# Scores of the second attention in pairs of heads: both banks awaited at once, four products, then two masks

## The chip, the cores and the metric

The kernel runs on one core of a Trainium2 chip. The metric is the device time of one execution, in microseconds. A core has four engines that compute, each with its own instruction queue worked off in order: TensorE (PE in the profile, its weight loads PEld), VectorE (DVE), ScalarE (ACT) and GpSimd (POOL). SyncE (SP) starts the transfers. The engines tell each other of finished work through semaphores.

## The reference, cut to what matters

The input is 16 sequences (batches below) of 512 tokens with 256 channels. Two blocks follow each other: a first attention with 16 heads of 16 channels, and a second block with an attention of 16 heads of 64 channels, then a mixture of experts. The change concerns the second attention:

```python
att = jnp.einsum('bhqd,bhkd->bhqk', q, k) / jnp.sqrt(jnp.float32(D))
mask = jnp.tril(jnp.ones((t, t), dtype=bool))
att = jnp.where(mask, att, jnp.float32(-jnp.inf))
att = jax.nn.softmax(att, axis=-1)
y = jnp.einsum('bhqk,bhkd->bhqd', att, v)
```

Its keys are shared by all heads (a latent part of 32 and a rotated part of 32 channels, the weights of the latent part being folded into the queries), so all heads multiply with the same two key tensors.

## The kernel before, in words

The 16 batches run one after the other. In each, TensorE does the first attention, the projections, the second attention, and the experts.

**Groups and units.** Both attentions take the heads in 4 groups of 4, and in each group the 512 query tokens in 4 tiles of 128, in the order 0, 1, 2, 3. One tile of one group is a unit; a batch's attention has 16 units (`UNITS`), and "unit 2 of a group" below is the one with query tile 2. Tile j needs the keys up to (j + 1) * 128, so units 0 to 3 have 128, 256, 384 and 512 columns of scores. In the second attention the products are never narrower than 256 columns (`m` in line 655).

**One unit, engine by engine.** TensorE makes the scores of the four heads, head q in PSUM bank q (`score`, lines 645 to 660). In the second attention a head takes three matmuls: the rounded keys `khh` (line 657), the rest `kll` (line 658), both with the head's queries as weights, in fp32r (fp32 in the profile's rows), and the mask (line 659), a bf16 matmul of 128 columns with the identity as weights that adds -1e30 above the diagonal of the last 128 columns. The mask ends the accumulation and raises `s_psum`. VectorE takes each head's negated row maximum (`maxima`, line 1192), ScalarE the exponential with its row sum (`exps`, line 953) into `prob`, raising `prob_ready` for each head. TensorE then transposes `prob` in blocks of 128 columns, four heads a block (`transpose_prob`, line 670, into bank 4 or 5), the blocks are copied to `probt` by VectorE (line 1200) or ScalarE (`copy_block`, shown at line 898 with all of ScalarE's copies), and TensorE multiplies them with the values into bank 6 (`weigh_values`, line 681). A group has ten blocks, numbered 0 to 9: unit 0 has block 0, unit 1 blocks 1 and 2, unit 2 blocks 3, 4 and 5, unit 3 blocks 6 to 9. Blocks 2, 5 and 8 are copied by ScalarE, the others by VectorE. Two banks serve all blocks, so the transposes of block n wait for the copy of block n - 2 (line 668).

**The order on TensorE** (`attend`, lines 693 to 717). For unit u it makes the scores of unit u + 1 first, then a first part of the transposes of unit u (`EARLY`: 1, 0, 1 or 2 blocks for tiles 0 to 3), the weighting of the values of unit u - 1, and the rest of the transposes of u. At a new group the transposed row sums come after the weighting (line 690). So the scores of unit 3 are followed by block 3, the weighting of unit 1, blocks 4 and 5, and the scores of the next group's unit 0. The scores of a unit use the banks of the unit before, so each head waits for the exponential of the same head of the unit before (line 651). The scores of unit 0 of the batch's second attention are made outside `attend` (line 837), before the last transposes of the queries (`transpose_q`, line 769).

**The order on VectorE** (`attend` there): the four maxima of unit u, then the copies of unit u - 1, and after the first unit of a new group the normalisation of the last group's output. **On ScalarE** (lines 973 to 992): the exponentials of heads 0 and 1 of unit u; in the second unit of groups 1 to 3 the copy of the last group's output from bank 6 (`copy_out`, line 967), which waits for the last weighting of that group; the exponentials of heads 2 and 3; then its copies of unit u - 1. GpSimd spreads the reciprocal row sums and SyncE moves only input and output; neither stands near the change.

Of the kernel before, what the change touches and what calls it, by code (L numbers as in the profile page):

```python
# [30 lines left out]
P = 128  # L31
NB, L, C = 16, 512, 256
NT = L // P
KC = C // P
H = 16
D = C // H
HP = 32
G = 4
NG = H // G
M = 1  # L40
NM = G // M
# [8 lines left out]
UNITS = NG * NT  # L50
# [23 lines left out]
def tile_of(u):  # L74
    return ORDER[u % NT]
# [24 lines left out]
def _build(nc, ctx, dram):  # L100
# [4 lines left out]
    def at(name, shape, dt, offset):  # L105
        return nc.alloc_sbuf_tensor_at(name, shape, dt, offset=offset)
# [7 lines left out]
    def new(name, shape, dt):  # L114
        x = at(name, shape, dt, place[0])
        place[0] += size(shape, dt)
        return x
# [12 lines left out]
    ident16 = new("ident16", [P, P], BF16)  # L130
    mask16 = new("mask16", [P, P], BF16)
# [53 lines left out]
    qkt = new("qkt", [SD, 2 * H, L], BF16)  # L185
    qt = at("qt", [P, H, L], F32R, region_q)
# [23 lines left out]
    khh = new("khh", [P, L], F32R)  # L210
    kll = new("kll", [P, L], F32R)
# [27 lines left out]
    bank = [scores[:, i] for i in range(4)]  # L239
    bank += [ctx.enter_context(nc.psum_tensor(f"bank{i}", [P, 512], F32))[:, :] for i in range(4, 8)]  # L240

    def sem(name):
        return ctx.enter_context(nc.semaphore(name))
# [59 lines left out]
    s_psum = Signal(sem("s_psum"), 2 * NM * UNITS)  # L303
    negmax_ready = Signal(sem("negmax_ready"), 2 * NM * UNITS)
    prob_ready = Signal(sem("prob_ready"), 2 * G * UNITS)
# [255 lines left out]
    def _(pe):  # L561
        mm = nc.tensor.matmul
# [7 lines left out]
        for g in range(NG):  # L570
            for q in range(G):
                h = g * G + q
# [15 lines left out]
        def transpose_first(b):  # L588
            for t in range(NT):
                pe.wait_ge(xn0_ready.sem, xn0_ready.at(b, t + 1))  # L590
                for k in range(KC):
                    ins = nc.tensor.transpose(bank[TOKEN_BANK + k][:, t * P:(t + 1) * P], xn0[:, t, k * P:(k + 1) * P], ident[:, :])
                    if t == NT - 1:
                        ins.then_inc(xt0_psum.sem, 1)
# [35 lines left out]
        def transpose_quad(b, n):  # L630
# [11 lines left out]
                                          stk[:, t % 2, quad * 8 + i].rearrange("p s d -> p (s d)"), ident16[:, :])  # L642
            ins.then_inc(stackt_psum.sem, 1)

        def score(b, a, u, part):
            g, j = u // NT, tile_of(u)
            n = (j + 1) * P
            for q in range(M * part, M * part + M):
                h = g * G + q
                if u > 0:  # L650
                    pe.wait_ge(prob_ready.sem, prob_ready.at(b, (a * UNITS + u - 1) * G + q + 1))
                if a == 0:
                    mm(bank[q][:, 0:n], qkt[:, h, j * P:(j + 1) * P], qkt[:, H + h, 0:n], start=True, stop=False)  # L653
                else:
                    m = max(n, 2 * P)
                    tok = qt[:, h, j * P:(j + 1) * P]
                    mm(bank[q][:, 0:m], tok, khh[:, 0:m], start=True, stop=False)  # L657
                    mm(bank[q][:, 0:m], tok, kll[:, 0:m], start=False, stop=False)  # L658
                ins = mm(bank[q][:, n - P:n], ident16[:, :], mask16[:, :], start=False, stop=True)  # L659
            ins.then_inc(s_psum.sem, 1)  # L660

        def transpose_prob(b, a, u, blocks):
            if 0 in blocks:
                pe.wait_ge(prob_ready.sem, prob_ready.at(b, (a * UNITS + u + 1) * G))
            for i in blocks:
                n = first_block(u) + i
                if n >= 2:
                    pe.wait_ge(*block_copied(b, a, n - 2))
                for q in range(G):
                    ins = nc.tensor.transpose(bank[4 + n % 2][:, q * P:(q + 1) * P], prob[:, u % 2, q, i * P:(i + 1) * P], ident[:, :])  # L670
                ins.then_inc(probt_psum.sem, 1)
# [21 lines left out]
        def attend(b, a, last):  # L693
            if a == 0 and b == 0:
                for part in range(NM):
                    score(b, a, 0, part)
            for u in range(UNITS):
                if u + 1 < UNITS:
                    for part in range(NM):
                        score(b, a, u + 1, part)  # L700
                if u == 0:
                    if a == 0:
                        pe.wait_ge(down_added.sem, down_added.at(b, 0))
                        pe.wait_ge(stackt_act.sem, stackt_act.at(b, 4 * NT))
                    else:
                        pe.wait_ge(qt_act.sem, qt_act.at(b, 2 * NT))
                        pe.wait_ge(qt_dve.sem, qt_dve.at(b, 2 * NT))
                        pe.wait_ge(vb_ready.sem, vb_ready.at(b, 1))
                early = EARLY[tile_of(u)]
                transpose_prob(b, a, u, range(early))  # L710
                if u > 0:
                    weigh_values(b, a, u - 1)
                    if u % NT == 0:
                        transpose_sums(b, a, u // NT - 1)
                transpose_prob(b, a, u, range(early, tile_of(u) + 1))
            transpose_sums(b, a, NG - 1)
            weigh_values(b, a, UNITS - 1)

            project_out(b, a, range(NG - 2))
            if a == 1 and not last:  # L720
                transpose_first(b + 1)
            project_out(b, a, range(NG - 2, NG))
# [87 lines left out]
        def sequence(b, last):  # L810
            if b == 0:
                pe.wait_ge(stackt_act.sem, stackt_act.at(b, 4 * NT))
            attend(b, 0, last)

            keep_busy(8, 6)
            transpose_tokens(b, 1, (0, 1))
            keep_busy(2, 6)
            hi_split(b, 1, 1)
            for n in range(2 * NT):
                project_q(b, n)  # L820
                if n == 0:
                    transpose_tokens(b, 1, (2, 3))
                if n == KV_STEP:
                    project_kv(b)
                if n > 1:
                    transpose_q(b, n - 2)
                if n == KV_STEP + 3:
                    pe.wait_ge(kv_copied.sem, kv_copied.at(b, 1))
                    settle(pe, pe_passed)
                    for t in range(NT):  # L830
                        ins = nc.tensor.transpose(bank[6][:, t * R:(t + 1) * R], kf[0:R, t * P:(t + 1) * P], ident[0:R, 0:R])
                    ins.then_inc(vb_psum.sem, 1)
            pe.wait_ge(kll_ready.sem, kll_ready.at(b, 1))
            pe.wait_ge(nope_ready.sem, nope_ready.at(b, 2 * NT))
            pe.wait_ge(rot_ready.sem, rot_ready.at(b, 2 * NT))
            for part in range(NM):
                score(b, 1, 0, part)
            transpose_q(b, 2 * NT - 2)
            transpose_q(b, 2 * NT - 1)
            attend(b, 1, last)  # L840

            if not last:
                for t in range(2):
                    project_qk(b + 1, t)
                    project_v(b + 1, t)
            transpose_tokens(b, 2)
            hi_split(b, 2)

            for m, (x_, w_) in enumerate(TERMS):
                if m == 2:  # L850
                    lo_split(b, 2)
                for k in range(KC):
                    ins = mm(bank[3][0:E, :], wgate[:, w_, k], XT[x_][:, k], start=m == 0 and k == 0, stop=m == 2 and k == KC - 1)
            ins.then_inc(gatet_psum.sem, 1)
            gate_up(b, 0, (0,))
            pe.wait_ge(gatet_copied.sem, gatet_copied.at(b, 1))
            settle(pe, pe_passed)
            for t in range(NT):
                ins = nc.tensor.transpose(bank[2][:, t * E:(t + 1) * E], lgt[0:E, t * P:(t + 1) * P], ident[0:E, 0:E])
            ins.then_inc(gate_psum.sem, 1)  # L860
            gate_up(b, 0, (1,))
            for e in range(NE + 1):
                if not last:
                    if e in PROJECT_AT:
                        project_qk(b + 1, PROJECT_AT[e])
                        project_v(b + 1, PROJECT_AT[e])
                    for n in QUADS_AT.get(e, ()):
                        transpose_quad(b + 1, n)
                if 1 <= e < NE:
                    spread_comb(b, e)  # L870
                if e + 1 < NE:
                    gate_up(b, e + 1)
                if e == NE and not last:
                    pe.wait_ge(hid_ready.sem, hid_ready.at(b, NE))
                    for part in range(NM):
                        score(b + 1, 0, 0, part)
                if e == 0:
                    transpose_comb(b)
                else:
                    down(b, e - 1)  # L880
# [595 lines left out]
```

## Time and profile before

| | |
|---|---|
| median of 3 runs | 3699.68 us (3697.11 to 3701.78) |
| the profiled execution | 3699.16 us, its span on the core 3697.5 us |
| TensorE busy | 3354.6 us, 91% of the span |
| VectorE busy | 2763.8 us, 75% |
| ScalarE busy | 2406.8 us, 65% |
| granted TensorE clock, mean over the span | 0.993 of full speed |

Busy time is the union of an engine's records. Matmuls overlap in the pipeline and the ends of their records are modelled, so a busy TensorE can hide short waits; the starts are what its stretches are measured by. Times in the rows are microseconds from the start of the span.

### The profile page before, as it was taken

What the parts mean: (1) busy time and instruction counts of PE and PEld (TensorE: products, weight loads), DVE (VectorE), ACT (ScalarE), POOL (GpSimd) and SP (SyncE); (2) the same over time, 40 slices, a digit from 0 to 9 for tenths busy, and PEclk for the clock granted to TensorE, in tenths of its full rate; (3) what the DMA queues carried; (4) which work ended last, traced back from release to release, by engine and by line L of the source; (5) the groups of instructions that cost most, each with busy time, mean ns of one, the idle gap of its engine ahead of it and who ended that gap; (6) DMA issues with size and microseconds to landing.
All of it is one profiled execution on the core that took longest, in us unless ns stands there. A gap on an engine that the chain in (4) does not pass through costs nothing.

```text
span 3697.5 us, 82731 instructions
## 1 busy us (share of the span) xinstructions
PE 3354.6 (91%) x31744; PEld 2632.8 (71%) x31744; DVE 2763.8 (75%) x5950; ACT 2406.8 (65%) x6426; POOL 1085.9 (29%) x778
## 2 busy tenths in 40 slices
PE   2599999999999999999999999999999999999998
PEld 2477677776767777677776767777677776767776
DVE  3676877878777776877778777777877778777775
ACT  1666667666676766667666676766667666676764
POOL 0424222242412424222242412424222242412420
PEclk9799999999999999999999999999999999999999
DMA  3000000000000000000000000000000000000000
GB/s 80 1 7 1 13 2 7 7 7 7 1 13 2 7 7 1 13 1 7 7 7 7 1 13 2 7 7 1 13 2 7 7 7 7 2 13 2 7 2 7
DMA packets 33766, 28.95 MB, mean 8 GB/s; under 512 B 8864, under 2 KB 33312, under 8 KB 33376
## 3 DMA queue, kind: packets, MB, share of 16 engines
q1 hardware_dynamic: 33376, 23.68, 2.2%
q8 instruction: 253, 4.15, 0.5%
q14 instruction: 137, 1.12, 0.1%
HBM read 15.28 MB, written 8.39 MB: 6 GB/s over the span
## 4 chain that ended last, share of the span: by engine, by line
PE 71%; ACT 14%; DVE 10%; issue 3%; POOL 1%; SPq 1%; DMA 0%; ACTq 0%; POOLq 0%; DVEq 0%
PE bank L670 14%; PE scores L782 11%; PE bank L681 8%; ACT prob L953 6%; PE scores L657 5%; PE bank L806 5%; PE scores L733 4%; PE scores L658 4%; PE scores L756 3%; PE bank L617 3%; PE bank L641 3%; PE scores L659 3%; DVE negmax L1192 2%; ACT qkt L898 2%; PE scores L653 1%
## 5 line engine op out<-in xcount | busy, mean ns | idle before, releaser
L953 ACT ACTIVATE prob<-scores,negmax 128x128 f32<-128x128 f32 (+3 forms) x2048 | 1057.8, 535 | 186.3 <-DVE negmax L1192 180.6
L1192 DVE TENSOR_REDUCE negmax<-scores 128x1 f32<-128x128 f32 (+3 forms) x2048 | 872.6, 481 | 56.9 <-PE scores L659 42.4
L670 PE MATMUL bank<-ident,prob 128*128 128x128 f32 x5120 | 725.6, 279 | 50.6 <-DVE probt L1200 43.6
L1200 DVE COPY probt<-bank 128x512 f32<-128x512 f32 x896 | 596.1, 683 | 171.0 <-PE bank L670 165.3
L670 PEld LDWEIGHTS bank<-ident,prob 128*128 128x128 f32 x5120 | 544.1, 141 | 163.6 <-issue 66.6
L659 PE MATMUL scores<-mask,ident 128*128 128x128 bf16 x2048 | 438.1, 225 | 0.0
L953 ACT ACTIVATION_READ_ACCUMULATOR prob<-scores,negmax 128x1 f32 x2048 | 436.1, 213 | 0.0
L657 PE MATMUL scores<-khh,qt 128*128 128x256 f32 (+2 forms) x1024 | 416.3, 407 | 13.3 <-POOL kll L545 13.3
L486 POOL TENSOR_TENSOR otl<-onm,oth 128x512 fp32r<-128x512 f32 x96 | 122.6, 1277 | 888.8 <-ACT oth L898 888.8
L497 POOL TENSOR_TENSOR rq<-ssq,expo 128x32 f32<-128x32 f32 x64 | 359.9, 5632 | 39.6 <-DVE ssq L1163 39.6
L481 POOL COPY rexp<-rsum 128x512 f32<-128x512 f32 x128 | 78.0, 610 | 981.8 <-DVE rsum L1204 981.8
L898 ACT ACTIVATE probt<-bank 128x512 f32<-128x512 f32 x384 | 232.8, 606 | 198.8 <-PE bank L670 198.8
L782 PE MATMUL scores<-xth,wgu 128*128 128x512 f32 x1152 | 335.9, 413 | 0.0
L658 PE MATMUL scores<-kll,qt 128*128 128x256 f32 (+2 forms) x1024 | 331.4, 324 | 0.0
L659 PEld LDWEIGHTS scores<-mask,ident 128*128 128x128 bf16 x2048 | 199.5, 97 | 135.8 <-issue 110.5
L653 PE MATMUL scores<-qkt 96*128 96x128 bf16 (+3 forms) x1024 | 261.1, 304 | 29.3 <-ACT prob L953 6.6
L898 ACT ACTIVATE qkt<-bank 96x1024 bf16<-96x1024 bf16 x256 | 243.7, 1015 | 66.5 <-PE bank L641 66.5
L782 PEld LDWEIGHTS scores<-xth,wgu 128*128 128x128 f32 x1152 | 215.6, 189 | 41.8 <-issue 0.3
L641 PE MATMUL bank<-ident,stk 128*128 128x128 bf16 x2048 | 146.8, 224 | 87.1 <-ACT qkt L898 59.2
L657 PEld LDWEIGHTS scores<-khh,qt 128*128 128x128 f32 x1024 | 203.1, 198 | 18.8 <-POOL kll L545 17.1
L806 PE MATMUL bank<-wd,hidh 128*128 128x256 f32 x1152 | 211.5, 283 | 1.8 <-DVE hidl L1378 1.8
L1373 DVE TENSOR_TENSOR sg<-scores,sg 128x512 f32<-128x512 f32 x144 | 99.1, 688 | 134.0 <-ACT sg L1049 134.0
(187 smaller groups left out, 6654.6 us busy)
## 6 DMA issues: line engine op xcount, KB each, us to landing
x_in<-in_x_rows SPq DMA_DIRECT2D x16, 512.0 KB, 3.8
out_rows<-x SPq DMA_DIRECT2D x16, 512.0 KB, 2.9
r_gu<-in_wg SPq DMA_DIRECT2D x2, 512.0 KB, 5.0
r_gu<-in_wu SPq DMA_DIRECT2D x2, 512.0 KB, 5.7
r_d<-in_wd SPq DMA_DIRECT2D x1, 1024.0 KB, 7.1
r_wqt<-in_wq_nope_t SPq DMA_DIRECT2D x1, 512.0 KB, 6.7
r_wqr<-in_wq SPq DMA_DIRECT2D x2, 256.0 KB, 8.3
r_wob<-in_wo SPq DMA_DIRECT2D x1, 512.0 KB, 5.3
```

Source lines behind the costliest of these rows:

```text
L497: nc.gpsimd.tensor_tensor(rq[:, s], ssq[:, s], expo[:, 0:1].to_broadcast([P, 2 * H]), ALU.pow).then_inc(rq_ready.sem, 1)
L653: mm(bank[q][:, 0:n], qkt[:, h, j * P:(j + 1) * P], qkt[:, H + h, 0:n], start=True, stop=False)
L657: mm(bank[q][:, 0:m], tok, khh[:, 0:m], start=True, stop=False)
L658: mm(bank[q][:, 0:m], tok, kll[:, 0:m], start=False, stop=False)
L659: ins = mm(bank[q][:, n - P:n], ident16[:, :], mask16[:, :], start=False, stop=True)
L670: ins = nc.tensor.transpose(bank[4 + n % 2][:, q * P:(q + 1) * P], prob[:, u % 2, q, i * P:(i + 1) * P], ident[:, :])
L782: ins = mm(bank[2 * s + w][:, :], wgu[:, w_, e, k, w * I:(w + 1) * I], XT[x_][:, k], start=m == 0 and k == 0, stop=m == 2 and k == KC - 1)
L806: ins = mm(bank[4 + t // 2][:, (t % 2) * C:(t % 2 + 1) * C], (hidh, hidl)[x_][:, s, t * P:(t + 1) * P], wd[:, w_, e], start=e == 0 and m = ...
L898: return nc.scalar.activation(out, in_, ACT.Copy, **k)
L953: nc.scalar.activation(prob[:, u % 2, q, 0:n], bank[q][:, 0:n], ACT.Exp, bias=negmax[:, a, u, q:q + 1], accum_out=sums[:, a, u, q:q + 1]). ...
L1192: nc.vector.tensor_reduce(negmax[:, a, u, M * part:M * part + M], scores[:, M * part:M * part + M, 0:n], axis=AX.X, op=ALU.max, negate=Tru ...
L1200: nc.vector.tensor_copy(probt[:, u % 2, i], bank[4 + n % 2][:, :]).then_inc(probt_dve.sem, 1)
```

## The change

The scores of the second attention are made for two heads at a time. `score_pair` waits once, for the exponential of the later head of the pair in the unit before, which frees both banks; then it issues the four products of both heads, then the two masks, each of which raises `s_psum` as before. The matmuls themselves, their number and their operands are the same. The first attention goes on as before with `score`.

```diff
+        def score_unit(b, a, u):
+            if a == 0:
+                for part in range(NM):
+                    score(b, a, u, part)
+            else:
+                for pair in range(G // 2):
+                    score_pair(b, u, (2 * pair, 2 * pair + 1))
+
+        def score_pair(b, u, pair):
+            g, j = u // NT, tile_of(u)
+            n = (j + 1) * P
+            m = max(n, 2 * P)
+            if u > 0:
+                pe.wait_ge(prob_ready.sem, prob_ready.at(b, (UNITS + u - 1) * G + pair[1] + 1))
+            for q in pair:
+                tok = qt[:, g * G + q, j * P:(j + 1) * P]
+                mm(bank[q][:, 0:m], tok, khh[:, 0:m], start=True, stop=False)
+                mm(bank[q][:, 0:m], tok, kll[:, 0:m], start=False, stop=False)
+            for q in pair:
+                mm(bank[q][:, n - P:n], ident16[:, :], mask16[:, :], start=False, stop=True).then_inc(s_psum.sem, 1)
+
         def score(b, a, u, part):
...
-                if a == 0:
-                    mm(bank[q][:, 0:n], qkt[:, h, j * P:(j + 1) * P], qkt[:, H + h, 0:n], start=True, stop=False)
-                else:
-                    m = max(n, 2 * P)
-                    tok = qt[:, h, j * P:(j + 1) * P]
-                    mm(bank[q][:, 0:m], tok, khh[:, 0:m], start=True, stop=False)
-                    mm(bank[q][:, 0:m], tok, kll[:, 0:m], start=False, stop=False)
+                mm(bank[q][:, 0:n], qkt[:, h, j * P:(j + 1) * P], qkt[:, H + h, 0:n], start=True, stop=False)
                 ins = mm(bank[q][:, n - P:n], ident16[:, :], mask16[:, :], start=False, stop=True)
             ins.then_inc(s_psum.sem, 1)
...
                 if u + 1 < UNITS:
-                    for part in range(NM):
-                        score(b, a, u + 1, part)
+                    score_unit(b, a, u + 1)
...
-            for part in range(NM):
-                score(b, 1, 0, part)
+            score_unit(b, 1, 0)
```

## Rows read from the trace of the kernel before

**Rows 1.** The page: the span, and busy time, share and instructions of each engine.
```profile
span 3697.5 us, 82731 instructions
PE 3354.6 (91%) x31744; PEld 2632.8 (71%) x31744; DVE 2763.8 (75%) x5950; ACT 2406.8 (65%) x6426; POOL 1085.9 (29%) x778
```

**Rows 2.** Windows, one group, batch 7: length, busy time by engine, clock, DMA share, GB/s.
```profile
1600.70:1615.84 15.14, 15.14 (x173) 11.67 (x174) 12.23 (x26) 11.31 (x37) 1.89 (x2) 1.00 0.01 2
```

**Rows 3.** Timeline, weight loads, the same group: start, us, instruction, shapes, [idle before].
```profile
1604.90 0.19 PEld L657 LDWEIGHTS scores<-khh,qt 128*128 128x128 f32 x1
...
1606.32 0.20 PEld L657 LDWEIGHTS scores<-khh,qt 128*128 128x128 f32 x1
...
1608.70 0.10 PEld L659 LDWEIGHTS scores<-mask,ident 128*128 128x128 bf16 x1 [0.27 <-issue]
...
1608.83 0.19 PEld L658 LDWEIGHTS scores<-kll,qt 128*128 128x128 f32 x1
...
1612.11 0.42 PEld L670 LDWEIGHTS bank<-ident,prob 128*128 128x128 f32 x4
```

**Rows 4.** Timeline, VectorE, the same group.
```profile
1601.76 0.69 DVE L1200 COPY probt<-bank 128x512 f32<-128x512 f32 x1 [0.96 <-PE bank L670]
1602.37 1.40 DVE L1192 TENSOR_REDUCE negmax<-scores 128x1 f32<-128x256 f32 x4
...
1608.98 2.48 DVE L1192 TENSOR_REDUCE negmax<-scores 128x1 f32<-128x512 f32 x4 [0.28 <-PE scores L659]
1611.38 0.68 DVE L1200 COPY probt<-bank 128x512 f32<-128x512 f32 x1
```

**Rows 5.** Timeline, ScalarE, the same group.
```profile
1604.65 0.60 ACT L898 ACTIVATE osb<-bank 128x512 f32<-128x512 f32 x1 [0.81 <-PE bank L681]
...
1605.94 0.21 ACT L953 ACTIVATION_READ_ACCUMULATOR prob<-scores,negmax 128x1 f32 x1
...
1614.79 0.19 ACT L953 ACTIVATION_READ_ACCUMULATOR prob<-scores,negmax 128x1 f32 x1
```

**Rows 6.** Timeline, TensorE: products with new weights each (experts); bf16 matmuls (first attention).
```profile
1661.58 0.39 PE L806 MATMUL bank<-wd,hidh 128*128 128x256 f32 x2
...
1661.92 0.39 PE L806 MATMUL bank<-wd,hidh 128*128 128x256 f32 x2
...
1713.53 0.22 PE L653 MATMUL scores<-qkt 96*128 96x128 bf16 x1
...
1713.94 0.22 PE L659 MATMUL scores<-mask,ident 128*128 128x128 bf16 x1
```

**Rows 7.** Line 659, weight loads: idle time before them, with no releaser, and how often.
```profile
  issue: 110.5, 512
```

**Rows 8.** Timeline, TensorE, the group of rows 2.
```profile
1601.48 0.36 PE L657 MATMUL scores<-khh,qt 128*128 128x256 f32 x1
...
1609.06 0.40 PE L658 MATMUL scores<-kll,qt 128*128 128x512 f32 x1
1609.30 0.23 PE L659 MATMUL scores<-mask,ident 128*128 128x128 bf16 x1
```

**Rows 9.** Timelines of TensorE, ScalarE and the weight loads, group 0 of that batch.
```profile
1572.25 0.66 PE L769 MATMUL bank<-ident,stq 128*128 128x128 f32 x4 [1.55 <-ACT qt L898]
...
1574.82 0.20 ACT L953 ACTIVATION_READ_ACCUMULATOR prob<-scores,negmax 128x1 f32 x1
...
1575.72 0.21 ACT L953 ACTIVATION_READ_ACCUMULATOR prob<-scores,negmax 128x1 f32 x1
...
1576.04 0.20 PEld L657 LDWEIGHTS scores<-khh,qt 128*128 128x128 f32 x1
```

**Rows 10.** Timelines of the weight loads and ScalarE, end of group 3 of that batch.
```profile
1627.25 0.42 PEld L670 LDWEIGHTS bank<-ident,prob 128*128 128x128 f32 x4
...
1627.94 0.60 ACT L898 ACTIVATE probt<-bank 128x512 f32<-128x512 f32 x1 [0.25 <-PE bank L670]
...
1628.69 0.47 PEld L670 LDWEIGHTS bank<-ident,prob 128*128 128x128 f32 x4
```

## The prediction

> **What bounds the kernel now.** I read the page first: TensorE is busy for 91% of the span and is the only engine near it [rows 1]. The share is an average, so next I took one group of the second attention, the fifteen microseconds between the same point of two groups, in the view of windows: TensorE 15.14 of 15.14 us, VectorE 12.23, ScalarE 11.31, at the full granted clock, 2.4 GHz [rows 2]. By that alone any TensorE time saved is time saved. What the reader should see next is that this is not so: in the timelines two points of a group are already held by another engine, with no visible gap, because TensorE's records overlap.
>
> The first point is the last transposed block of unit 2 (block 5 of the group). Its weight load starts at 1612.11 [rows 3]. It needs the copy of block 3, since both use one bank; VectorE starts that copy at 1611.38 and takes 0.68, so it ends at 1612.06, 0.05 before the load [rows 4]. VectorE could not start it sooner: its queue runs the four maxima of unit 3 first, 2.48 us from 1608.98, after 0.28 idle for the first mask of unit 3 [rows 4]. So the chain first mask of unit 3, four maxima, copy of block 3, transposes of block 5 has no slack, and TensorE is just on time.
>
> The second point is unit 2's scores, the heads of which wait one by one for unit 1's exponentials. ScalarE runs two of these, then the copy of the group's output (1604.65, after 0.81 idle for TensorE), then the other two; the last ends at 1605.94 + 0.21 = 1606.15 [rows 5]. Unit 2's fourth head is loaded at 1606.32 [rows 3], 0.17 later: just covered.
>
> **The change, part by part.**
>
> *What TensorE saves.* A mask costs the time from the end of the second product's stream, where the mask's weights are loaded, to the next first product's stream. That stream begins when its own weights are in, which is when the load after them (the second product's) starts: 1608.70 to 1608.83, 0.13 us [rows 3]. Most of it is the next product's float32 load, which a short mask can't hide. In a pair two masks follow each other, and bf16 matmuls with 128 columns and new weights each follow at 0.06 (seven steps from 1713.53 to 1713.94) [rows 6]. Between the two heads the loads hide behind streams, as where three products with new weights take 0.34 [rows 6]. So a pair's masks cost 0.06 + 0.13 = 0.19 where two cost 0.26: 0.07 saved a pair, 0.14 a unit. No row has two masks in a row, so I bound it: nothing saved, if the second mask costs its 0.13 too, and 0.13, if it costs nothing. I take 0.07, since the bf16 run is the same kind of instruction.
>
> The loading of the masks' weights was preceded by idle time 512 times, 110.5 us in all [rows 7]: it begins only when the product before it is through, which the heads of 384 and 512 columns show. A pair has one such place, not two.
>
> The Trainium skill, TensorE: Matmul & The Clock Gate, Back-to-back issue gap, speaks against the change: it gives about 81 ns for each load and matmul of 128 columns in a sustained stream. By it the second mask would cost 0.02 more and the sum below would come out about 5 us higher, an estimate from that page. The trace disagrees: 0.06 in the run of bf16 matmuls [rows 6].
>
> *What comes later.* The first mask of a pair now stands behind two more products. In unit 3 a product streams 512 columns in 0.24 (1609.06 to 1609.30) [rows 8], the other one in 0.23 (1608.83 to 1609.06) [rows 3, 8], so the first mask is 0.47 later. VectorE already idles for it, and behind its waiting maximum stand the other three and the copies of blocks 3 and 4; all move by 0.47, and so do block 5's transposes. TensorE reaches them 0.14 sooner and waits about 0.6. From the start of unit 3's scores to block 5: +0.47, with the unit's own saving swallowed.
>
> In the narrower units the first mask is late by less and has cover. Unit 1's maxima start at 1602.37, behind VectorE's copy of 1601.76 [rows 4], and that copy hides the shift but for hundredths. Unit 0's last exponential ends at 1614.79 + 0.19 = 1614.98 [rows 5], and the scores that need it begin one period after 1601.48 [rows 8], at 1616.62. If those covers went, each unit would cost up to two streams of 256 columns, half of 0.47. Units 0 and 1 so keep their 0.14 each.
>
> *One wait for both banks.* Unit 2 starts at 1604.90 [rows 3]; its heads take (1606.32 - 1604.90)/3 = 0.47 to 0.48 each, so a pair takes 0.89. The first pair is through at 1605.79. The second now needs the last exponential: 1606.15 and 0.05 for the signal, 1606.20. TensorE waits 0.41; behind the wait stand all its later matmuls, first the weighting of values. The pair ends at 1607.09, where the fourth head ended at 1606.32 + 0.48 = 1606.80: +0.29. It can't move forward: the output copy before these exponentials waits for TensorE itself.
>
> That holds for groups 1 to 3. Group 0 has no output copy, but less lead. Its unit 2 needs unit 1's second exponential, 1574.82 + 0.20, so starts at 1575.07; that pair ends at 1575.96, the fourth exponential at 1575.72 + 0.21 releases the second pair at 1575.98, which ends at 1576.87. Before, the fourth head was loaded at 1576.04 and ended at 1576.52 [rows 9]: +0.35. The savings of units 0 and 1 of this group are hidden: TensorE waits 1.55 for ScalarE's copy in between [rows 9], and then for these exponentials.
>
> In the last group no scores stand between unit 2's and unit 3's transposes. Block 5, loaded at 1627.25, is copied by ScalarE from 1627.94 (0.60 us), and block 7, loaded at 1628.69, needs that copy [rows 10]. With 0.47 more the copy runs from 1628.41 to 1629.01 and block 7 loads at 1629.06: +0.37 in place of 0.47.
>
> *The sum.* Group 0: 0.35 + 0.47 = 0.82. Groups 1 and 2: -0.14 - 0.14 + 0.29 + 0.47 = 0.48 each. Group 3: 0.38. Together 2.16 us a batch, and 16 batches make 34.6 us. The profiled execution took 3699.16 us (span 3697.5), 0.5 below the median of the three runs shown, so 3733.8; I say 3734. The first attention, the first scores of each batch (VectorE and ScalarE hold what follows) and all transfers are untouched and cost nothing.
>
> **The rivals.**
>
> *The saving stands, the waits are covered: faster.* For it: TensorE busy without a gap [rows 2]. Fifteen units of 0.14 in 16 batches are 33.6 us, so 3666. It needs 0.61 us of slack (0.47 and 0.14) between the copy of block 3 and block 5's load; that is the point from which it decides, and the rows show 0.05, the signal alone [rows 3, 4]. Chance 0.04.
>
> *Only VectorE's chain holds, unit 2's pairs find their exponentials done: no change.* Then group 0 has -0.14 + 0.47 = 0.33, groups 1 and 2 -0.42 + 0.47 = 0.05 each, group 3 -0.42 + 0.38 = -0.04: 0.39 a batch, 6.2 us, 3705. For it: 0.17 us of margin on the fourth head today. Against: the pair comes 0.41 too early [rows 3, 5]. Chance 0.06.
>
> *The second mask saves nothing, or the delays reach further: slower still.* Sixteen pairs of a batch carry a saving in my sum (twelve in units 0 and 1, four in the second pairs of unit 2), 256 in all; without it 18 us more, 3752. If the later maxima and exponentials of unit 2 also hold unit 3's second pair, or unit 3's hold the next group's unit 0, 0.1 us each would be 0.1 x 2 x 4 x 16 = 13 us on top. Chance of ending beyond 3752: 0.05.
>
> **How the numbers follow.** The likeliest case, 0.85, is the sum: 3734. Its range comes from the one unknown price: 18 us more where a pair saves nothing, and at 0.13 saved, 0.06 more than taken, 256 pairs give 15 us less, 3719, which I round to 3718 to 3752. The other two cases, 0.10 together, are left out. Counted by 0.2%, about 7 us, which is what a measurement of this kernel can tell from no change: slower 0.90 (the sum and the case beyond it), within it 0.06, faster 0.04.
>
> **What would show it.** Right: a group of the second attention takes about 15.6 us in place of 15.14; VectorE's idle time before unit 3's maxima grows from 0.28 to about 0.75; TensorE shows a gap of about 0.6 before block 5, released by VectorE's copy, and one of about 0.4 before unit 2's second pair, released by ScalarE; the loads before masks idle 256 times, not 512. Wrong: no gap at block 5, for then VectorE's chain had slack I did not see; two masks more than 0.1 apart, for then the saving is smaller; or new gaps in units 0 and 1, for then the covers named above are thinner than I read them.

## The result and the profile after

The changed kernel takes 3734.87 us (median of four runs, 3733.46 to 3736.37), the kernel before 3699.9: a ratio of 1.0095, 95% interval 1.0082 to 1.0108. It is slower by about 35 us, as forecast (3734, in 3718 to 3752). The page shows a span 34.4 longer with the same instructions, and TensorE a little less busy than in [rows 1].

```profile
span 3731.9 us, 82731 instructions
...
PE 3349.9 (90%) x31744; PEld 2655.3 (71%) x31744; DVE 2751.1 (74%) x5950; ACT 2418.1 (65%) x6426; POOL 1085.8 (29%) x778
```

The view of windows for one group of the changed kernel (from the scores of one unit 1 to the next; columns as in [rows 2]): 15.61 us in place of 15.14, with 0.62 us of visible idle time on TensorE that was not there. TensorE has less busy time, 14.99 for 15.14, and the group is longer.

```profile
1600.45:1616.06 15.61, 14.99 (x175) 11.98 (x174) 11.90 (x25) 11.51 (x38) 1.89 (x2) 1.00 0.01 2
```

Where the idle time stands is seen in the timeline of the weight loads of that group (line numbers have moved: 661 and 662 are the products, 664 the masks, 685 the transposes):

```profile
1604.56 0.12 PEld L664 LDWEIGHTS scores<-mask,ident 128*128 128x128 bf16 x2 [0.16 <-issue]
1605.07 0.19 PEld L661 LDWEIGHTS scores<-khh,qt 128*128 128x128 f32 x1 [0.39 <-ACT prob L966]
...
1608.31 0.12 PEld L664 LDWEIGHTS scores<-mask,ident 128*128 128x128 bf16 x2 [0.28 <-issue]
1608.38 0.19 PEld L661 LDWEIGHTS scores<-khh,qt 128*128 128x128 f32 x1
...
1610.66 0.42 PEld L685 LDWEIGHTS bank<-ident,prob 128*128 128x128 f32 x4 [0.20 <-issue]
1611.71 0.42 PEld L685 LDWEIGHTS bank<-ident,prob 128*128 128x128 f32 x4 [0.64 <-DVE probt L1213]
```

Two lines answer to [rows 3]. Unit 2's second pair (1605.07) waits 0.39 for ScalarE, where the fourth head of before was just covered. Block 5 (1611.71) waits 0.64 for VectorE's copy of block 3, where it had no visible wait. VectorE's timeline tells why, beside [rows 4]:

```profile
1608.58 2.48 DVE L1205 TENSOR_REDUCE negmax<-scores 128x1 f32<-128x512 f32 x4 [0.75 <-PE scores L664]
1610.98 1.28 DVE L1213 COPY probt<-bank 128x512 f32<-128x512 f32 x2
```

The four maxima take 2.48 as before, but VectorE now idles 0.75 ahead of them, not 0.28: the first mask came 0.47 later, and everything in VectorE's queue moved by it. ScalarE's last exponential of unit 1 ends at 1604.81 + 0.21 = 1605.02, and the second pair loads 0.05 behind it:

```profile
1604.81 0.21 ACT L966 ACTIVATION_READ_ACCUMULATOR prob<-scores,negmax 128x1 f32 x1
```

The other ends of the second attention answer to [rows 9] and [rows 10]: group 0's unit 2 now waits 0.70 for ScalarE, where the kernel before shows no wait, and at the end of group 3 (unit 3's scores begin at 1638.47) block 5 stands at 1642.91 and block 7 at 1644.26, waiting for ScalarE's copy (weight loads; the last line is the start of the same scores in the kernel before):

```profile
1588.55 0.19 PEld L661 LDWEIGHTS scores<-khh,qt 128*128 128x128 f32 x1 [0.70 <-ACT prob L966]
...
1638.47 0.19 PEld L661 LDWEIGHTS scores<-khh,qt 128*128 128x128 f32 x1
...
1642.91 0.42 PEld L685 LDWEIGHTS bank<-ident,prob 128*128 128x128 f32 x4 [0.64 <-DVE probt L1213]
1643.58 0.42 PEld L685 LDWEIGHTS bank<-ident,prob 128*128 128x128 f32 x4 [0.24 <-ACT prob L966]
1644.26 0.42 PEld L685 LDWEIGHTS bank<-ident,prob 128*128 128x128 f32 x4 [0.26 <-ACT probt L911]
```
```profile
1623.27 0.19 PEld L657 LDWEIGHTS scores<-khh,qt 128*128 128x128 f32 x1
```

The table gives the time from the start of one unit's scores to the next one's, worked out from the starts of the first head's weight load of each unit: medians over the batches, in us (group 2 repeats group 1, and group 3 up to its unit 3). The runs e1 to e11 are told in the next section; e6 repeats the row of e3, e7 that of the kernel before, e9 and e11 that of the changed kernel, all within 0.01.

| kernel | group 0: 0 to 1 | 1 to 2 | 2 to 3 | 3 to 0 | group 1: 0 to 1 | 1 to 2 | 2 to 3 | 3 to 0 |
|---|---|---|---|---|---|---|---|---|
| before | 5.14 | 1.98 | 3.23 | 4.37 | 4.09 | 3.44 | 3.24 | 4.37 |
| changed | 5.15 | 2.44 | 3.12 | 4.83 | 3.95 | 3.30 | 3.52 | 4.83 |
| e1, joint wait alone | 5.14 | 2.44 | 3.22 | 4.37 | 4.09 | 3.44 | 3.59 | 4.37 |
| e2, order alone | 5.14 | 1.98 | 3.22 | 4.83 | 3.95 | 3.30 | 3.17 | 4.83 |
| e3, narrow units | 5.14 | 1.98 | 3.23 | 4.37 | 3.95 | 3.30 | 3.23 | 4.37 |
| e4, copy first | 5.14 | 2.44 | 3.12 | 4.24 | 4.31 | 3.30 | 3.52 | 4.24 |
| e8, own waits, copy first | 5.14 | 1.98 | 3.22 | 4.24 | 4.08 | 3.30 | 3.16 | 4.23 |
| e10, own waits, not unit 3 | 5.15 | 1.98 | 3.22 | 4.37 | 3.95 | 3.30 | 3.16 | 4.37 |

### The profile page after: what moved, and what is told of

It reads as the page before. It is cut to its first block, busy times and chain, and to the rows that moved or that the text cites. A ratio compares the mean times of both kernels' runs of the same rounds, so it can differ in the third digit from the quotient of the medians.

```text
span 3731.9 us, 82731 instructions
## 1 busy us (share of the span) xinstructions
PE 3349.9 (90%) x31744; PEld 2655.3 (71%) x31744; DVE 2751.1 (74%) x5950; ACT 2418.1 (65%) x6426; POOL 1085.8 (29%) x778
## 4 chain that ended last, share of the span: by engine, by line
PE 63%; ACT 15%; DVE 15%; issue 4%; POOL 1%; SPq 1%; DMA 0%; ACTq 0%; POOLq 0%; DVEq 0%
PE bank L685 12%; PE scores L796 11%; ACT prob L966 8%; PE bank L696 7%; DVE negmax L1205 6%; PE bank L820 5%; PE scores L747 4%; PE scores L661 4%; PE scores L662 3%; PE scores L770 3%; PE bank L617 3%; PE bank L641 2%; ACT qkt L911 2%; DVE probt L1213 2%; PE scores L673 1%
## 5 line engine op out<-in xcount | busy, mean ns | idle before, releaser
L685 PE MATMUL bank<-ident,prob 128*128 128x128 f32 x5120 | 745.0, 280 | 70.2 <-DVE probt L1213 62.1
L661 PE MATMUL scores<-khh,qt 128*128 128x256 f32 (+2 forms) x1024 | 368.4, 371 | 28.6 <-ACT prob L966 15.3
L662 PE MATMUL scores<-kll,qt 128*128 128x256 f32 (+2 forms) x1024 | 322.6, 326 | 0.0
L674 PE MATMUL scores<-mask,ident 128*128 128x128 bf16 x1024 | 202.6, 221 | 0.0
L662 PEld LDWEIGHTS scores<-kll,qt 128*128 128x128 f32 x1024 | 197.7, 193 | 5.4
```

## The experiments

**e1, the joint wait alone.** Each head's mask goes back behind its own products.

```diff
             for q in pair:
                 tok = qt[:, g * G + q, j * P:(j + 1) * P]
                 mm(bank[q][:, 0:m], tok, khh[:, 0:m], start=True, stop=False)
                 mm(bank[q][:, 0:m], tok, kll[:, 0:m], start=False, stop=False)
-            for q in pair:
                 mm(bank[q][:, n - P:n], ident16[:, :], mask16[:, :], start=False, stop=True).then_inc(s_psum.sem, 1)
```

> One wait for both banks, but each head's mask straight behind its own products, as before the change. Theory (two separate losses: the joint wait in unit 2, the late first mask in unit 3): no gap before block 5, VectorE idles 0.28 before unit 3's maxima as before; nothing saved on masks. Unit 2's second pair still starts at the last exponential, 0.05 behind it, and then takes 2 x 0.48: +0.36 in groups 1 to 3; group 0 +0.47, as its first pair waits for the second exponential. 1.55 us a batch, 24.8 in 16: about 3725 us. Rival (only the order of the masks costs, the joint wait is covered): 3700 us and no wait inside unit 2.

Measured: 3720.93 us against 3696.77 of the kernel before on that chip, ratio 1.0063 (1.0046 to 1.0080): 24 us, where 24.8 were expected. Weight loads and VectorE, group 2 of a batch:

```profile
1614.52 0.19 PEld L661 LDWEIGHTS scores<-khh,qt 128*128 128x128 f32 x1 [0.27 <-ACT prob L965]
```
```profile
1617.64 2.48 DVE L1204 TENSOR_REDUCE negmax<-scores 128x1 f32<-128x512 f32 x4 [0.28 <-PE scores L663]
```

Unit 2 waits inside for ScalarE and takes 3.59, 0.35 more than before. VectorE's idle time is back at 0.28, and the step from unit 3 to unit 0 at 4.37. The joint wait is a loss by itself, and the late mask has no part in it.

**e2, the order alone.** Each head waits for its own bank, ahead of its own products; the two masks still come last.

```diff
-            if u > 0:
-                pe.wait_ge(prob_ready.sem, prob_ready.at(b, (UNITS + u - 1) * G + pair[1] + 1))
             for q in pair:
+                if u > 0:
+                    pe.wait_ge(prob_ready.sem, prob_ready.at(b, (UNITS + u - 1) * G + q + 1))
```

> Four products, then two masks, but each head waits for its own bank before its own first product. Theory: unit 3's late first mask still costs 0.46 in groups 0 to 2 and 0.32 to 0.37 in group 3; unit 2 no longer loses: about -0.06 in groups 1 to 3, -0.11 in group 0; units 0 and 1 keep -0.14 each. Group 0 +0.36, groups 1 and 2 +0.13 each, group 3 +0.03: 0.65 a batch, 10.4 in 16, about 3710 us, with the gap of 0.6 before block 5 and hardly any in unit 2. Rival (the joint wait is the whole loss): the saving stands alone, 15 units of 0.14, about 3666 us, and no gap before block 5.

Measured: 3714.71 us against 3696.77, ratio 1.0047 (1.0032 to 1.0062): 18 us, not 10. The units did what the theory said: unit 2 takes 3.17, unit 3 still 4.83. Weight loads at block 5, group 2:

```profile
1618.44 0.42 PEld L685 LDWEIGHTS bank<-ident,prob 128*128 128x128 f32 x4 [0.64 <-DVE probt L1213]
```

So the late mask is a loss of its own too. The 8 us too much are not in these steps: in seven batches the granted clock fell to 0.50 behind the first unit (below), and these took 1.23 us more each than the others, from the start of one second attention to the next: 8.6 us.

**e3, narrow units alone.** Pairs, with the joint wait, in units 0 and 1; units 2 and 3 head by head.

```diff
-                for pair in range(G // 2):
-                    score_pair(b, u, (2 * pair, 2 * pair + 1))
+                for heads in (((0, 1), (2, 3)) if tile_of(u) < 2 else ((0,), (1,), (2,), (3,))):
+                    score_pair(b, u, heads)
...
-                pe.wait_ge(prob_ready.sem, prob_ready.at(b, (UNITS + u - 1) * G + pair[1] + 1))
+                pe.wait_ge(prob_ready.sem, prob_ready.at(b, (UNITS + u - 1) * G + pair[-1] + 1))
```

> Pairs with the joint wait in units 0 and 1 only, units 2 and 3 head by head as before the change. Theory: both losses are gone and the narrow units of groups 1 to 3 keep 0.14 each: 6 x 0.14 = 0.86 a batch, 13.8 in 16, about 3686 us, faster than before. Rival (a late first mask costs in the narrow units too, up to two streams of 256 columns, 0.23, against 0.14 saved): about +0.09 x 6 x 16 = 9 us, 3709 us.

Measured: 3692.08 us against 3696.77, ratio 0.9987 (0.9978 to 0.9996): faster, but by 5 us, not 14. The table shows each narrow unit at its -0.14 and nothing given back, so the rival is out. What took two thirds of the gain was again the clock, in seven batches (e6 takes that away).

**e4, VectorE's copy first.** The changed kernel, with the copy of block 3 ahead of the last maximum of unit 3 (the list `mine` of VectorE's blocks is now made ahead of the lines shown).

```diff
                 if u < UNITS and (u > 0 or a == 0 and b == 0):
                     for part in range(NM):
+                        if a == 1 and tile_of(u) == 3 and part == NM - 1:
+                            copy_block(b, a, u - 1, mine.pop(0))
                         maxima(b, a, u, part)
```

> The changed kernel, but VectorE copies block 3 ahead of its last maximum of unit 3, not behind it. Theory (block 5 waits for VectorE's queue of four maxima and a copy): the gap before block 5 goes, unit 3's scores to the next group's unit 0 take about 4.23 us in place of 4.83; in exchange the last exponential of unit 3 ends about 0.6 later and unit 0's second pair waits about 0.4 for it. Net -0.18 in groups 0 to 2, about -0.04 in group 3: -0.58 a batch, -9 us against the changed kernel, about 3726 us. Rival (block 5's late start is due to something else, such as TensorE itself or the banks): the 0.6 stays and the time is 3735 us or more.

Measured: 3719.31 us against 3696.77, ratio 1.0061 (1.0046 to 1.0076), 22.5 above the kernel before, where the changed kernel is 35 above it; 26 were expected. Weight loads, then VectorE, group 1:

```profile
1605.53 0.88 PEld L685 LDWEIGHTS bank<-ident,prob 128*128 128x128 f32 x8 [0.20 <-issue]
...
1607.40 0.19 PEld L661 LDWEIGHTS scores<-khh,qt 128*128 128x128 f32 x1 [0.33 <-ACT prob L966]
```
```profile
1603.45 1.89 DVE L1205 TENSOR_REDUCE negmax<-scores 128x1 f32<-128x512 f32 x3 [0.75 <-PE scores L664]
1605.26 0.68 DVE L1213 COPY probt<-bank 128x512 f32<-128x512 f32 x1
```

Blocks 4 and 5 are now one row of eight transposes without a gap, although VectorE still idles 0.75 for the late mask. So it was VectorE's queue, four maxima and then the copy, that held block 5. The price moved as expected: unit 0's second pair waits 0.33 for the exponential that the copy delayed.

**e6 and e7, the batch's first unit.** e6 is e3 without pairs in it; e7 is the kernel before with pairs in it alone.

```diff
-                for heads in (((0, 1), (2, 3)) if tile_of(u) < 2 else ((0,), (1,), (2,), (3,))):
+                for heads in (((0, 1), (2, 3)) if tile_of(u) < 2 and u > 0 else ((0,), (1,), (2,), (3,))):
...
-                for heads in (((0, 1), (2, 3)) if tile_of(u) < 2 else ((0,), (1,), (2,), (3,))):
+                for heads in (((0, 1), (2, 3)) if u == 0 else ((0,), (1,), (2,), (3,))):
```

> Pairs in units 0 and 1 only, but not in the batch's very first unit, whose scores are made before the last transposes of the queries. In the run with all narrow units paired, the units took the predicted times, and yet the granted clock stood at 0.50 for about 3.4 us in seven batches, just behind TensorE's two idle stretches there, one of 0.18 us that is new and one of 1.55 us that stood there before. Theory (the new idle stretch, which the shortened first unit leaves, brings the clock down): with the first unit head by head again the 0.18 and the low clock go and the whole narrow saving shows, 6 x 0.14 x 16 = 13.8 us below the kernel before, about 3683 us where that one takes 3697. Rival (the low clock is chance, or belongs to the shorter batch): as before, about 5 us below it, 3692 us.

> The kernel before the change with pairs in the batch's first unit alone: 0.14 us of TensorE work less in each batch, where TensorE then waits for ScalarE anyway. Theory (the idle stretch it leaves brings the clock down in some batches): no unit takes less from start to start, the granted clock is 0.50 behind the first unit in several batches, at 0.8 to 1.5 us each: 3 to 10 us slower than before, 3700 to 3707 us where that takes 3697. Rival: 3697 us, no low clock in the second attention but the one of before.

Measured: e6 3685.78 us against 3699.4, ratio 0.9963 (0.9949 to 0.9976), 13.6 below it: the whole of the expected 13.8. Its group takes 14.85 us in the view of windows, TensorE without a gap:

```profile
1583.74:1598.59 14.85, 14.85 (x174) 11.56 (x173) 11.91 (x25) 11.28 (x38) 1.90 (x2) 1.00 0.01 2
```

e7 took 3701.72 against 3699.4, ratio 1.0009 (1.0001 to 1.0018): 2.3 us slower with less TensorE work. The sign is as expected, though the interval begins next to no change, and the size is below the 3 to 10. In the profiled execution two batches met the low clock and took 1.56 us more each than the others, 3.1 together. One of them, windows of e7 behind the first unit (the clock is the number after the busy times):

```profile
1349.00:1350.00 1.00, 0.11 (x1) 0.11 (x2) 0.00 (x0) 1.00 (x4) 0.00 (x0) 1.00 0.00 0
1350.00:1351.00 1.00, 1.00 (x9) 0.92 (x9) 0.42 (x1) 0.32 (x1) 0.00 (x0) 0.93 0.00 0
1351.00:1352.00 1.00, 1.00 (x7) 0.84 (x6) 0.94 (x3) 0.36 (x1) 0.00 (x0) 0.50 0.00 0
1352.00:1353.00 1.00, 1.00 (x7) 0.91 (x7) 0.66 (x2) 1.00 (x6) 0.00 (x0) 0.50 0.00 0
```

**e8, own waits, copy first.** e2 and e4 together, with the first unit head by head.

> Four products and then two masks, but each head waits for its own bank; VectorE copies block 3 ahead of its last maximum of unit 3; the batch's first unit head by head. Theory: both losses of the change are gone and nearly all units keep 0.14: unit 2 about -0.07 in groups 1 to 3 and -0.01 in group 0 as in the run with own waits, unit 3 -0.13 in groups 0 to 2, unit 1 -0.14, unit 0 about -0.07, as its last head meets the exponential that the copy made later. Group 0 -0.15, groups 1 and 2 -0.42 each, group 3 -0.28: 1.27 a batch, about 20 us below the kernel before, 3677 us. Rival (the delayed exponentials hold unit 0 for longer, up to the 0.36 seen with the joint wait): about -0.85 a batch or less, 3683 us or slower.

Measured: 3686.57 us against 3699.4, ratio 0.9964 (0.9952 to 0.9976): 12.8 below it, not 20. Two terms were sized wrongly. Unit 0 gained 0.01, not 0.07 (4.08 in the table), and at the end of group 3 I had counted nothing for the delayed exponentials: with no scores in between, block 6 waits for the last of them (weight loads), 5.26 behind the start of unit 3's scores at 1617.19, where the kernel before has it 5.04 behind. The two terms are 0.18 and 0.22 a batch, 6.4 of the 7 us that are missing.

```profile
1622.45 0.69 PEld L685 LDWEIGHTS bank<-ident,prob 128*128 128x128 f32 x6 [0.99 <-ACT prob L966]
```

**e9 and e11, the changed kernel without and with its paired first unit.** e9 takes e7's condition as `u > 0`; e11 is the changed kernel again.

> The changed kernel with the batch's first unit head by head. Theory: no low clock behind the first unit, all other units as in the changed kernel, 2.0 us a batch more than before: 31 to 32 us above the kernel before, 3728 us. Rival (the low clock has to do with the longer batch and not with the first unit): 35 us above it, as the changed kernel, and the low clock again in about five batches.

> The changed kernel once more, beside the kernel before on this chip, for a second look at its granted clock. If the low clock goes with the paired first unit, the profile shows 0.50 in several batches behind the first unit again, and the time is 33 to 36 us above the kernel before. If it is chance, the batches with it may be none.

Measured: e9 3733.19 us against 3699.4, ratio 1.0090 (1.0077 to 1.0104), 33.8 above it, 2 more than expected; its four executions run from 30.6 to 35.2 above it, the profiled one being the lowest. By the steps from batch to batch it loses 1.99 us a batch, as expected. e11 3738.03 against 3698.86, ratio 1.0105 (1.0091 to 1.0119), 39 above it, more than the 36 expected. The profiles are clear: no low clock behind the first unit in e9, five batches with it in e11. The times are not: the intervals overlap, so what the clock costs the changed kernel is read from batches (below), not from these two.

**e10, what was left over.** Pairs with own waits in units 0, 1 and 2; unit 3 and the first unit head by head; VectorE's order as before. The edit of the waits is that of e2.

```diff
-                for pair in range(G // 2):
-                    score_pair(b, u, (2 * pair, 2 * pair + 1))
+                for heads in (((0, 1), (2, 3)) if u > 0 and tile_of(u) < 3 else ((0,), (1,), (2,), (3,))):
+                    score_pair(b, u, heads)
```

> What the runs so far say is good, alone: pairs, each head waiting for its own bank, in units 0, 1 and 2; unit 3 and the batch's first unit head by head; VectorE's order as before the change. Theory: the narrow units' 0.86 a batch and unit 2's 0.07 in groups 1 to 3 and 0.01 in group 0, 1.08 a batch: 17 us below the kernel before, about 3682 us where that takes 3699. Rival (the later first mask of unit 2, 0.35, holds what follows, as in unit 3): up to 0.28 in each of four units 2, 18 us given back, 3699 us.

Measured: 3681.45 us against 3698.86, ratio 0.9952 (0.9938 to 0.9965), 17.4 below it and the lowest ratio of all, though its interval overlaps those of e6 and e8. Its group, windows:

```profile
1583.01:1597.79 14.78, 14.78 (x175) 11.65 (x173) 11.94 (x25) 11.28 (x38) 1.90 (x2) 1.00 0.01 2
```

So the idea of the change holds where nothing waits for the first mask or for the later bank; the two places named in the prediction made it a loss, and the low clock behind the paired first unit added to it.

## Why the prediction was right

*Two points of a group are held by other engines.* Right, and shown by taking each away: the joint wait alone costs 24 us (e1), without it unit 2's loss is gone (e2), and with VectorE's copy ahead block 5's gap is gone (e4).

*What TensorE saves.* 0.07 a pair was taken from a run of bf16 matmuls. Units 0 and 1 of the changed kernel take 3.95 and 3.30 where 4.09 and 3.44 stood: 0.14 each. The idle places before the masks' loads went from 512 to 254 (line 664, weight loads), where 256 were named:

```profile
  issue: 55.5, 254
```

Of two masks together, the second starts 0.07 behind the first, in 502 of the 512 pairs of the changed kernel (65 to 68 ns), where 0.06 was taken. One pair, and its second mask alone in a narrower window:

```profile
1639.52 0.28 PE L664 MATMUL scores<-mask,ident 128*128 128x128 bf16 x2
```
```profile
1639.58 0.22 PE L664 MATMUL scores<-mask,ident 128*128 128x128 bf16 x1
```

The estimate by the Trainium skill's page (TensorE: Matmul & The Clock Gate, Back-to-back issue gap) of 0.08 for such a step is above what these pairs show.

*What comes later.* +0.47 from unit 3's scores to block 5 was expected, +0.46 measured (4.83 for 4.37). The covers named for the narrow units held: in e3, where nothing else moves, they keep their full 0.14.

*One wait for both banks.* Group 1's unit 2: +0.29 expected, +0.28 measured. Group 0's: +0.35 expected; 0.46 less 0.11, so 0.35. End of group 3: block 7 was expected 0.37 later; from unit 3's start to it took 1644.26 - 1638.47 = 5.79, before 1628.69 - 1623.27 = 5.42.

*The sum.* To block 7 of the last group a batch lost 1.74 + 0.37 = 2.11 us, where the sum had 2.16. From the start of one second attention to the next (15 such steps), eleven batches took 1.95 more on average, so 0.16 came back behind it: by the starts of the weight loads, 0.05 ahead of the weighting that follows block 7 and most of the rest ahead of the first transposes behind the output projection. That makes the sum about 3 us too large over 16 batches. Four batches took 2.76 more, and they are those with the low clock. A fifth, the last batch, has no such step, but from its first unit to its last it took 58.30 like those four, where the others took 57.50. So the low clock added about 5 x 0.8 = 4 us. The prediction had called the first scores of each batch untouched and put them at nothing, though the change pairs them too. The agreement to 1 us with the median is therefore luck in part; the terms are not. One slip changes nothing: in the second rival's sum group 3 is -0.42 + 0.37 = -0.05, and the time stays 3705.

## What to carry to other kernels

A busy share of 100% on one engine does not say that its work is the bound: look for the loads that start one signal's length (0.05 us here) behind another engine's result, since there the slack is zero and a reordering that delays that engine's input can cost its full delay (0.46 of 0.47 us here). When matmuls are regrouped to save on weight loads, ask what each accumulation's last matmul releases, and which queue stands behind it. A wait put for two buffers at once is paid where the later buffer is produced just in time, and in e2 keeping the waits apart cost nothing: the narrow units take the same 3.95 and 3.30.

## What was not expected of the hardware

TensorE's granted clock. In the changed kernel it stood at 0.50, the lower level of 1.2 GHz, in five batches, each time behind the batch's first unit. The windows of one (clock: the number after the busy times):

```profile
1809.00:1810.00 1.00, 0.00 (x0) 0.00 (x0) 0.14 (x1) 1.00 (x6) 0.00 (x0) 1.00 0.00 0
1810.00:1811.00 1.00, 0.96 (x8) 0.94 (x8) 0.27 (x1) 0.47 (x1) 0.00 (x0) 0.95 0.00 0
1811.00:1812.00 1.00, 1.00 (x7) 0.92 (x6) 0.97 (x3) 0.09 (x1) 0.00 (x0) 0.50 0.00 0
1812.00:1813.00 1.00, 1.00 (x8) 0.91 (x7) 0.55 (x3) 0.93 (x4) 0.00 (x0) 0.50 0.00 0
1813.00:1814.00 1.00, 1.00 (x5) 1.00 (x4) 0.80 (x3) 0.89 (x4) 0.00 (x0) 0.50 0.00 0
```

Ahead of it, behind the first unit's scores, TensorE had idled twice (its timeline):

```profile
1807.86 0.63 PE L783 MATMUL bank<-ident,stq 128*128 128x128 f32 x4 [0.18 <-issue]
1810.04 0.66 PE L783 MATMUL bank<-ident,stq 128*128 128x128 f32 x4 [1.55 <-ACT qt L911]
```

The 1.55 stands in the kernel before as well [rows 9], and there the clock stayed at its upper level in that place in all 16 batches. The 0.18 is about what the pairs saved in the first unit, work that nothing waited for: the next unit starts 5.15 behind it, before 5.14. The six profiles with pairs in the first unit (changed, e2, e3, e4, e7, e11) show the low clock there in 5, 7, 7, 5, 2 and 5 batches, the six without (before, e1, e6, e8, e9, e10) in none. e3 against e6 gives its price in time: two kernels that differ in the first unit alone stood 5 and 14 us below the kernel before, so about 9 us for seven batches. It is no matter of the profiled executions alone: the mean granted clock of e3's ten executions is 0.989 to 0.990, that of e6's four 0.992 to 0.994. By the steps from batch to batch a hit costs from 0.8 us (the changed kernel) to 1.6 us (e7). Which batches it hits differs between two profiles of the same program (e11 has others than the changed kernel). The Trainium skill, TensorE: Matmul & The Clock Gate, The HAM clock gate, says that the clock follows how busy the engine has lately been and knows two levels; the rows show the same two levels, and the fall behind idle time. The 0.18 stands in all 16 batches of the six profiles with a paired first unit and in none of the other six, so the pairs there bring the clock down. That they do it through this idle time, and not through their order of matmuls, is likely but not shown, and why only 2 to 7 batches are hit stays open.
